# One-hot products spread over seven groups, and one tile of rows loaded row by row from two queues

## The chip, the cores and the metric

The kernel runs on one core of a Trainium2 chip. The metric is the device time of one execution in microseconds. The core has TensorE (matrix products), VectorE and ScalarE (elementwise work), GpSimd (here: gathers) and SyncE (here: transfers), each with an instruction queue of its own that is worked off in order.

## The reference

One graph layer over 6,250 nodes of 96 features and 100,000 edges that are sorted by destination, with 8 heads of 12:

```
Q, K, V = x Wq + bq, x Wk + bk, x Wv + bv          (nodes)
E       = edge_attr We + be                        (edges)
score   = exp(clip(sum_per_head(K[src] Q[dst] / sqrt(12) * E), -5, 5))
h       = segment_sum(V[src] score, dst) / (segment_sum(score, dst) + 1e-6)
out     = layernorm(x + h)
```

Everything is float32.

## The kernel before

**Tiling.** Edges are cut into 96 groups of 8 tiles of 128 edges and three shorter groups at the end (8, 4 and 2 tiles). Eight groups are a turn; twelve turns hold the 96 groups. Turn 0 and the end are written out, turns 1 to 10 are a loop whose body holds eight groups (engine_turns, line 214). A prologue computes K and V for all nodes into kv_table in DRAM (rows of 192 floats, 768 bytes) and Q into q_table.

**One group.** K and V rows of the sources come into kv[:, k], one of eight slots. GpSimd loads them by one indirect gather per tile (line 419), eight groups ahead; a slot is free when msg of the group that used it is done. Q rows are picked on TensorE by products with a 0/1 matrix (to_edges_q, line 467), out of a window of q_table that ScalarE's queue loads (load_windows, line 246). E comes from to_edges_e (481). VectorE multiplies (qk, line 1038; qke, 1047), sums per head (1056), clips, builds place, the 0/1 matrix of destinations (875), and, after ScalarE's Exp, msg (1071). TensorE adds place x msg and the rows carried from the group before in the bank psA (products, 539 and 542). ScalarE copies psA into accs, a ring of four (704), and SyncE stores it to acc_table (349).

**One-hot tiles.** From turn 1 on, four of the eight tiles of group 7 (PK = 7, PT0 = 4) aren't gathered. In groups 0 to 5 of the turn VectorE makes 49 one-hot matrices of node number against edge (make_onehots, line 897; 9 and five times 8, in a ring of 16), and TensorE multiplies each by three bfloat16 parts of x (pick_nodes, 493), 147 products into the bank ps_pick. In group 6 ScalarE copies the result (694), TensorE turns it into K and V (convert_picked, 505) and ScalarE copies these into kv[:, 7] (keep_picked, 657). The edge numbers come by a broadcast load of SyncE (339) and a cast on VectorE (903).

**Queues.** The order of each queue is written out by hand. SyncE's, per group (windows, line 325): read the store address into a register (value_load, 316), wait for the store before, wait for the copy of this group, store it. In group 5 of a turn it also loads xb and hb (359, 363) for the finished rows, and in group 6 it waits for hb, stores the output (322) and waits until that has landed (353). ScalarE's queue issues, after the two Exps of a group (weights, 685), the loads of rel, ea, the two query windows and idx of later groups. Both read addresses by the helper in load_windows: one load of all values into registers, a bounds check for each, then the transfers.

Of the kernel before, what the change touches and what calls it, by code (L numbers as in the profile page):

```python
# [4 lines left out]
P = 128  # L5
# [6 lines left out]
T = 8  # L12
# [24 lines left out]
PK, PT0 = 7, 4  # L37
PE_EDGES = (T - PT0) * P
OH, OH_FIRST = 16, 12
XP_CHUNKS = 5  # L40
OH_SHARE = (9, 8, 8, 8, 8, 8)
# [16 lines left out]
def gnn_program(nc, xT, ones, xrows, src, src_group, dst_group, dst_tile, eaT, w_node, w_edge, out):  # L58
# [10 lines left out]
    with ctx:  # L69
# [56 lines left out]

        idx = sb("idx", [P, U, T], i32)
# [68 lines left out]
        log_done, fin_done = sem("log_done"), sem("fin_done")  # L196
        x_in, x_hi, x_rest, x_mid, x_parts = sem("x_in"), sem("x_hi"), sem("x_rest"), sem("x_mid"), sem("x_parts")
# [12 lines left out]
        def onehots(k):  # L210

            return range(sum(OH_SHARE[:k]), sum(OH_SHARE[:k + 1])) if k < len(OH_SHARE) else range(0)

        def engine_turns(eng, body):

            for k in range(U):
                body(0, k, k)
            with eng.Fori(1, TURNS - 1) as r:  # L220
                for k in range(U):
                    body(r, k, U + k)
            for at in range(NB - U, NG + 1):
                body(at // U, at % U, at)

        def edge_pass(first):

            def pooled(at):

                return PT0 if first and U <= at < NB and at % U == PK else tiles(at)  # L230
# [24 lines left out]
            with nc.Block() as block:  # L255

                @block.sync
                def _(sp):
# [66 lines left out]
                    def windows(r, k, at):  # L325
# [9 lines left out]
                        if first and k == 3 and at + U < NB:  # L335
                            if at >= U:
                                sp.wait_ge(src_cast, r)
                                sp.sem_inc(stores_begun, 1)
                            sp.dma_start(src_wide[:], src_group[bass.ds(U * r + U + PK, 1), PT0 * P:GE]
                                         .broadcast_to([P, PE_EDGES])).then_inc(src_in, 16)  # L340
# [8 lines left out]
                        sp.dma_start(acc_table[bass.ds(base, P), :], accs[:, k % 4]).then_inc(acc_out, 16)  # L349
                        if first and k == CUT + 1 and at >= U:  # L350
                            batch_out(r)
                            sp.wait_ge(ob_out, 16 * r)
                            sp.sem_inc(ob_free, 1)
# [39 lines left out]
                def _(pool):  # L393
# [9 lines left out]
                    def gathers(r, k, at):  # L403

                        if at >= NG:
                            return
# [7 lines left out]
                        for t in range(pooled(at)):  # L414
                            sources = bass.IndirectOffsetOnAxis(ap=idx[:, k, t:t + 1], axis=0)
                            if first and at < XG:
                                pool.indirect_dma_start(xg[:, k, t], None, xrows, sources).then_inc(xg_in[k], 16)  # L417
                            else:
                                pool.indirect_dma_start(kv[:, k, t], None, kv_table, sources  # L419
                                                        ).then_inc(kv_in[k], 16)  # L420

                    engine_turns(pool, gathers)
                    for s in range(U):
                        groups = len(range(s, NG, U)) - (1 if first and s < XG else 0)
                        missing = (T - TAIL_TILES[s]) if s < len(TAIL_TILES) else 0
                        if first and s == PK:
                            missing = (T - PT0) * (TURNS - 1)
# [7 lines left out]
                def _(pe):  # L435
# [57 lines left out]
                    def pick_nodes(r, k):  # L493


                        if k == 0:
# [8 lines left out]
                    def convert_picked(r, half):  # L505

                        if half == 0:
                            pe.wait_ge(picked_up, r)
                        else:
                            pe.wait_ge(pconv_up, 2 * r)  # L510
# [76 lines left out]
                def _(act):  # L587
# [69 lines left out]
                    def keep_picked(r, half):  # L657

                        act.wait_ge(pconv_mm, 2 * r - 1 + half)
                        nc.scalar.activation(  # L660
                            kv[:, PK, PT0 + 2 * half:PT0 + 2 * half + 2],
# [23 lines left out]
                    def weights(r, k, at):  # L685
# [6 lines left out]
                        if first and U <= at < NB and k == PK - 1:  # L692
                            act.wait_ge(oh_used, NW * r + 1)
# [6 lines left out]
                        if 1 <= at <= NB:  # L700
                            if at >= 5:
# [3 lines left out]
                                                 ).then_inc(evac_done, 1)  # L705
                        if first and U <= at < NB:
# [4 lines left out]
                        if at < NG:  # L711
# [11 lines left out]
                            if first and U <= at < NB and k == PK - 1:  # L723
                                keep_picked(r, 0)
                                keep_picked(r, 1)
# [20 lines left out]
                def _(dve):  # L746
# [150 lines left out]
                    def make_onehots(r, k):  # L897


                        if k == 0:  # L900
# [103 lines left out]
                    def arithmetic(r, k, at):  # L1004
# [18 lines left out]
                        if first and U <= at < NB and k < len(OH_SHARE):  # L1023
# [191 lines left out]
```

## Time and profile before

| | |
|---|---|
| runs, median (lowest to highest) | 1039.92 us (1036.92 to 1046.69), 3 runs |
| the profiled execution: own time, span | 1039.9 us, 1038.0 us |
| TensorE: matmul busy, weight loads busy | 912.4 us (88%), 754.9 us (73%) |
| VectorE, GpSimd, ScalarE busy | 807.0 us (78%), 712.7 us (69%), 130.2 us (13%) |
| mean granted clock of TensorE | 0.882 of full |
| transfers | 128,527 packets, 176.77 MB |

The span runs from the first to the last instruction; the device time has a little more around it. Busy time leaves out register, branch, semaphore and transfer-issuing instructions: SyncE has no busy time at all by that count, and ScalarE's 13% says nothing of how full its queue is. These have to be read from the queues' own rows. A releaser is inferred from semaphore events, and "issue" stands for idle time in which an engine waited for nothing that the profile shows.

### The profile page before, as it was taken

What the parts mean: (1) busy time and instruction counts of PE and PEld (TensorE: products, weight loads), DVE (VectorE), ACT (ScalarE), POOL (GpSimd) and SP (SyncE); (2) the same over time, 40 slices, a digit from 0 to 9 for tenths busy, and PEclk for the clock granted to TensorE, in tenths of its full rate; (3) what the DMA queues carried; (4) which work ended last, traced back from release to release, by engine and by line L of the source; (5) the groups of instructions that cost most, each with busy time, mean ns of one, the idle gap of its engine ahead of it and who ended that gap; (6) DMA issues with size and microseconds to landing.
All of it is one profiled execution on the core that took longest, in us unless ns stands there. A gap on an engine that the chain in (4) does not pass through costs nothing.

```text
span 1038.0 us, 21281 instructions
## 1 busy us (share of the span) xinstructions
PE 912.4 (88%) x6103; PEld 754.9 (73%) x6103; DVE 807.0 (78%) x1514; ACT 130.2 (13%) x449; POOL 712.7 (69%) x745
## 2 busy tenths in 40 slices
PE   5984779979979979979979969979979979979984
PEld 5984777768768767768768758768768768767773
DVE  2434798977978976878978977977978978978875
ACT  2452220010110010010010010010010010010010
POOL 6776577777777776677777767777777777777000
PEclk9867667998998987998998988988989989989975
DMA  7789576676676675566675775775675675676341
GB/s 195 245 257 312 150 191 152 164 174 173 162 176 171 171 183 148 145 184 169 167 181 157 178 187 137 177 188 141 178 187 140 175 197 137 173 196 150 91 113 45
DMA packets 128527, 176.77 MB, mean 170 GB/s; under 512 B 73187, under 2 KB 88004, under 8 KB 128364
## 3 DMA queue, kind: packets, MB, share of 16 engines
q0 software_dynamic: 34912, 71.02, 27.3%
q10 hardware_dynamic: 66104, 68.44, 26.5%
q1 hardware_dynamic: 27476, 36.91, 11.3%
q8 instruction: 15, 0.25, 0.1%
q14 instruction: 20, 0.16, 0.0%
HBM read 156.34 MB, written 19.94 MB: 170 GB/s over the span
## 4 chain that ended last, share of the span: by engine, by line
PE 80%; DMA 9%; DVE 4%; ACTq 3%; issue 2%; ACT 0%; SPq 0%; PEld 0%; DVEq 0%
PE ps_pick L501 34%; PE psE L488 18%; PE psA L539 15%; DMA qwin<-q_table 7%; PE psQ L475 4%; PE psA L542 2%; DMA xt<-xT 2%; PE ps_pick L512 1%; ACTq L248 1%; PE psQ L459 1%; PE psE L447 1%; ACTq L251 1%; PE psA L571 1%; DVE qke L1047 1%; ACTq L243 1%
## 5 line engine op out<-in xcount | busy, mean ns | idle before, releaser
L419 POOL DMA_INDIRECT kv<-kv_table,idx x706 | 680.5, 964 | 239.5 <-issue 223.7
L501 PE MATMUL ps_pick<-xg,q_parts 128*96 128x512 bf16 x1221 | 283.3, 382 | 0.0
L488 PE MATMUL psE<-we,ea 97*128 97x96 f32 x1564 | 225.7, 305 | 1.4 <-DVE qke L1047 1.3
L539 PEld LDWEIGHTS psA<-msg,place 128*128 128x128 f32 x1564 | 215.4, 215 | 14.6 <-DVE place L875 4.7
L501 PEld LDWEIGHTS ps_pick<-xg,q_parts 128*96 128x96 bf16 x1221 | 149.1, 124 | 103.4 <-issue 2.7
L539 PE MATMUL psA<-msg,place 128*128 128x104 f32 x1564 | 216.9, 299 | 5.6 <-DVE msg L1071 5.5
L488 PEld LDWEIGHTS psE<-we,ea 97*128 97x128 f32 x1564 | 212.6, 218 | 2.1 <-issue 2.1
L875 DVE TENSOR_TENSOR place<-psI,rel_tile 128x1152 f32<-128x1152 f32 (+1 forms) x99 | 132.6, 1339 | 64.3 <-PE psA L542 63.6
L475 PE MATMUL psQ<-qwin,pick 126*128 126x96 bf16 x782 | 56.1, 221 | 91.7 <-DMA qwin<-q_table 89.0
L908 DVE TENSOR_SCALAR xg<-src_short,node_of 128x512 bf16<-128x512 int16 x407 | 128.2, 375 | 0.7 <-PE ps_pick L501 0.3
L1038 DVE TENSOR_TENSOR qk<-psQ,kv 128x768 f32<-128x768 f32 (+1 forms) x99 | 92.6, 936 | 42.9 <-PE psQ L475 27.4
L475 PEld LDWEIGHTS psQ<-qwin,pick 126*128 126x128 bf16 x782 | 49.1, 108 | 96.3 <-issue 67.7
L1047 DVE TENSOR_TENSOR qke<-psE,qk 128x768 f32<-128x768 f32 (+1 forms) x99 | 93.8, 947 | 32.4 <-PE psE L488 20.7
L704 ACT ACTIVATE accs<-psA 128x104 f32<-128x104 f32 x96 | 24.7, 257 | 684.1 <-PE psA L542 631.7
L1056 DVE TENSOR_REDUCE logit<-qke 128x64 f32<-128x768 f32 (+1 forms) x99 | 93.1, 941 | 8.3 <-DVE qke L1047 0.5
L1071 DVE TENSOR_TENSOR msg<-kv,psW 128x768 f32<-128x768 f32 (+1 forms) x99 | 92.5, 934 | 0.3 <-ACT psW L716 0.3
L501 PE MATMUL ps_pick<-xt,q_parts 128*96 128x512 bf16 x396 | 90.9, 379 | 0.0
L501 PEld LDWEIGHTS ps_pick<-xt,q_parts 128*96 128x96 bf16 x396 | 48.7, 123 | 36.8
L866 DVE TENSOR_SCALAR pick<-rel,query_id 126x1024 bf16<-126x1024 bf16 x99 | 47.8, 484 | 1.2 <-DMA rel<-rel_table 1.0
L908 DVE TENSOR_SCALAR xt<-src_short,node_of 128x512 bf16<-128x512 int16 x132 | 42.9, 384 | 0.0
L417 POOL DMA_INDIRECT xg<-xrows,idx x32 | 31.5, 986 | 13.5 <-issue 9.4
L542 PE MATMUL psA<-accs,place 128*128 128x104 f32 x192 | 39.8, 291 | 0.0
(139 smaller groups left out, 469.5 us busy)
## 6 DMA issues: line engine op xcount, KB each, us to landing
ea<-eaT ACTq DMA_DIRECT2D x97, 384.0 KB
rel<-rel_table ACTq DMA_DIRECT2D x96, 256.0 KB, 4.4
kv<-kv_table,idx POOLq DMA_INDIRECT x706
acc_table<-accs SPq DMA_DIRECT2D x97, 52.0 KB
qwin<-q_table ACTq DMA_DIRECT2D x194, 23.6 KB
hb<-acc_table SPq DMA_DIRECT2D x12, 260.0 KB, 3.3
q_table<-q_parts SPq DMA_DIRECT2D x4, 720.0 KB, 5.8
xb<-xrows SPq DMA_DIRECT2D x12, 240.0 KB, 2.8
```

Of the source, the lines that this page charges most:

```text
L419: pool.indirect_dma_start(kv[:, k, t], None, kv_table, sources).then_inc(kv_in[k], 16)
L475: last = nc.tensor.matmul(psQ[:, t % 2, t // 2 * D:(t // 2 + 1) * D], pick[0:QR, k % 2, t * P:(t + 1) * P], qwin[0:QR, k % 2, t // (T // 2 ...
L488: last = nc.tensor.matmul(psE[:, t % 2, t // 2 * D:(t // 2 + 1) * D], ea[:, k % 2, t * P:(t + 1) * P], we[:], start=True, stop=True)
L501: last = nc.tensor.matmul(ps_pick[0:D, 0:PE_EDGES], q_parts[:, t, s], onehot_of(t), start=(t == 0 and s == 0), stop=(t == NW - 1 and s == 2))
L539: last = nc.tensor.matmul(psA[:, 0:ML], place[:, s, t], msg[:, s, t], start=opens, stop=closes)
L542: last = nc.tensor.matmul(psA[:, 0:ML], place[:, s, T], accs[:, (k - 1) % 4], start=False, stop=(at < NB))
L875: nc.vector.tensor_tensor(place[:, k % 2, 0:np_], ps_ids.unsqueeze(1).broadcast_to([P, np_, P]), rel_tile[:, bass.ds(g * T1, np_)].unsquee ...
L908: nc.vector.tensor_scalar(onehot_of(t), src_short[:], node_of[:, t:t + 1], None, ALU.is_equal).then_inc(oh_made, 1)
L1038: nc.vector.tensor_tensor(qk[:, 0:nt].rearrange("p (t b) d -> p b t d", **by_bank), psQ[:, :, 0:nt // 2 * D].rearrange("p b (t d) -> p b t ...
L1047: nc.vector.tensor_tensor(qke[:, 0:nt].rearrange("p (t b) d -> p b t d", **by_bank), psE[:, :, 0:nt // 2 * D].rearrange("p b (t d) -> p b ...
L1056: nc.vector.tensor_reduce(logit[:, 0:nt * H], qke[:, 0:nt].rearrange("p t (h d) -> p (t h) d", h=H), AX.X, ALU.add).then_inc(logit_done, 1)
L1071: nc.vector.tensor_tensor(msg[:, s, 0:nt, 0:D].rearrange("p t (h d) -> p t h d", h=H), kv[:, k, 0:nt, D:2 * D].rearrange("p t (h d) -> p t ...
```

## The change

PK becomes 1: the tiles that aren't gathered are those of group 1 of each turn. Their one-hot matrices are made and multiplied in groups 1 to 7 of the turn before, seven a group in a ring of 14, and the conversion stands in group 0. One more tile of that group, tile 3, isn't gathered either: during groups 1 to 7 of the turn before, SyncE loads 84 of its 128 rows, twelve a group, and during groups 2 to 7 ScalarE's queue loads the other 44, seven or eight a group. Each row is a transfer of its own from kv_table, from an address in a register; the row numbers come by a small load to SBUF once a turn (row_idx). VectorE's qk of group 1 waits for both queues' rows. In turn 1, for which there are no one-hot products yet, group 1 gathers seven tiles; in the other turns three; the four tiles of group 97 all come from one-hot products. The rest of the diff moves counts and waits to these places.

```diff
 T1 = T + 1
 BATCH_STEPS = 14
 CUT = 5
-PK, PT0 = 7, 4
+PK, PT0 = 1, 4
 PE_EDGES = (T - PT0) * P
-OH, OH_FIRST = 16, 12
+OH, OH_FIRST = 14, 12
 XP_CHUNKS = 5
-OH_SHARE = (9, 8, 8, 8, 8, 8)
+OH_SHARE = 7
+RT = 3
+SP_ROWS, ACT_ROWS = 12, 44
 BATCH_PLACES = {(0, 2): (0,), (0, 4): (1,), (1, 0): (2,), (1, 4): (3,), (2, 0): (4,), (2, 2): (5,), (2, 4): (6,),
                 (3, 2): (7,), (3, 4): (8,), (4, 2): (9,), (4, 3): (10,), (4, 4): (11,), (4, 5): (12,), (5, 4): (13,)}
 LAST_SUMS = (9, 20)
...
             def pooled(at):
-                return PT0 if first and U <= at < NB and at % U == PK else tiles(at)
+                if not first or at < U or at % U != PK:
+                    return tiles(at)
+                if at < 2 * U:
+                    return T - 1
+                return PT0 - 1 if at < NB else 0
+
+            def load_rows(eng, r, first_row, rows, landed):
+
+
+                _, nodes = nc.values_load_multi_w_load_instructions(
+                    row_idx[0:1, 0, first_row:first_row + rows], engines=[eng.engine], min_val=0, max_val=NR - 1)
+                for n in range(rows):
+                    p = first_row + n
+                    eng.dma_start(kv[p:p + 1, PK, RT], kv_table[bass.ds(nodes[n], 1), :]).then_inc(landed, 16)
             def load_rel(eng, r, k):
         if at >= U:
             sp.wait_ge(src_cast, r)
             sp.sem_inc(stores_begun, 1)
-        sp.dma_start(src_wide[:], src_group[bass.ds(U * r + U + PK, 1), PT0 * P:GE]
-                     .broadcast_to([P, PE_EDGES])).then_inc(src_in, 16)
+        sp.dma_start(src_wide[:], src_picked[bass.ds(r + 1, 1), :].broadcast_to([P, PE_EDGES])
+                     ).then_inc(src_in, 16)
+    if first and k == 0 and at + U < NB:
+        if at >= U:
+            sp.wait_ge(row_in[1], 16 * ACT_ROWS * r)
+            sp.sem_inc(stores_begun, 1)
+        sp.dma_start(row_idx[0:1, 0], src_rows[bass.ds(r, 1), :]).then_inc(row_idx_in, 16)
     base = base_of(g)
     if at >= 1:
         sp.wait_ge(acc_out, 16 * g)
         sp.sem_inc(stores_begun, 1)
     sp.wait_ge(evac_done, g + 1)
     sp.dma_start(acc_table[bass.ds(base, P), :], accs[:, k % 4]).then_inc(acc_out, 16)
+    if first and k >= 1 and at + U < NB:
+        if k == 1:
+            sp.wait_ge(row_idx_in, 16 * (r + 1))
+            sp.sem_inc(stores_begun, 1)
+        load_rows(sp, r, SP_ROWS * (k - 1), SP_ROWS, row_in[0])
     if first and k == CUT + 1 and at >= U:
         batch_out(r)
         sp.wait_ge(ob_out, 16 * r)
...
         pool.wait_ge(kv_out, 16 * len(KV_CHUNKS))
     pool.wait_ge(idx_in[k], 16 * (r + 1))
     pool.sem_inc(gathers_begun, 1)
-    for t in range(pooled(at)):
+    for t in [t for t in range(tiles(at)) if (t != RT if pooled(at) == T - 1 else t < pooled(at))]:
         sources = bass.IndirectOffsetOnAxis(ap=idx[:, k, t:t + 1], axis=0)
         if first and at < XG:
             pool.indirect_dma_start(xg[:, k, t], None, xrows, sources).then_inc(xg_in[k], 16)
...
     def products(r, k, at):
         g = U * r + k
-        picks = first and U <= at < NB
+        converts = first and k == 0 and 2 * U <= at <= NB
+        if converts:
+            convert_picked(r, 0)
         if at + 1 < NG:
-            if picks and k == PK - 1:
-                convert_picked(r, 0)
             to_edges_q(r, k + 1, at + 1)
+        if converts:
+            convert_picked(r, 1)
+        if at + 1 < NG:
             to_edges_e(r, k + 1, at + 1)
-            if picks and k == PK - 1:
-                convert_picked(r, 1)
-            if picks and k < len(OH_SHARE):
-                pick_nodes(r, k)
+        if first and k >= 1 and U <= at < NB:
+            pick_nodes(r, k)
         if at < NG:
             s = k % 2
             pe.wait_ge(place_done, g + 1)
...
         leading_x(at - 2)
     if first and 3 <= at < 3 + XP_CHUNKS:
         middle_x(at - 3)
-    if first and U <= at < NB and k == PK - 1:
-        act.wait_ge(oh_used, NW * r + 1)
+    converts = first and k == 0 and 2 * U <= at <= NB
+    if converts:
+        act.wait_ge(oh_used, NW * r - NW + 1)
         nc.scalar.activation(x_edges[0:D], ps_pick[0:D, 0:PE_EDGES], ACT.Copy).then_inc(picked_up, 1)
     if first and at == NB:
         batch_square(r)
         act.wait_ge(sum_done, g)
         nc.scalar.activation(accs[:, (k - 1) % 4], psA[:, 0:ML], ACT.Copy
                              ).then_inc(evac_done, 1)
+    if converts:
+        keep_picked(r, 0, at)
+        keep_picked(r, 1, at)
     if first and U <= at < NB:
         if k == 3:
             batch_square(r)
...
         if at + U < NG and not (first and at < XG):
             act.dma_start(idx[:, k], src[bass.ds(g + U, 1)].rearrange("o p t -> (o p) t")
                           ).then_inc(idx_in[k], 16)
+        if first and k >= 2 and at + U < NB:
+            if k == 2:
+                act.wait_ge(row_idx_in, 16 * (r + 1))
+                act.sem_inc(rows_begun, 1)
+            shares = [ACT_ROWS * j // 6 for j in range(7)]
+            load_rows(act, r, 7 * SP_ROWS + shares[k - 2], shares[k - 1] - shares[k - 2], row_in[1])
     act.sem_inc(pconv_up, 1)
     engine_turns(act, weights)
...
         dve.wait_ge(conv_up, T // 2 * (k + 1))
     else:
         fills = r if first and k < XG else r + 1
-        if first and k == PK and at >= U:
-            dve.wait_ge(kv_in[k], 16 * (PT0 * r + T))
-            dve.wait_ge(pconv_up, 2 * r + 1)
+        if first and k == PK and U <= at < NB:
+            dve.wait_ge(row_in[0], 16 * 7 * SP_ROWS * r)
+            dve.wait_ge(row_in[1], 16 * ACT_ROWS * r)
+        if first and k == PK and U <= at < 2 * U:
+            dve.wait_ge(kv_in[k], 16 * (T - 1))
+        elif first and k == PK and at >= 2 * U:
+            if at < NB:
+                dve.wait_ge(kv_in[k], 16 * ((PT0 - 1) * r + T - PT0))
+            dve.wait_ge(pconv_up, 2 * r - 1)
         else:
             dve.wait_ge(kv_in[k], 16 * (T * fills - (T - nt)))
     by_bank = dict(b=2, t=nt // 2)
         dst_pad[g, :held] = dst[first_edge:first_edge + held]
         ea_pad[g, :held] = ea[first_edge:first_edge + held]
         first_edge += held
+    src_picked = np.zeros((TURNS, PE_EDGES), src.dtype)
+    for r in range(TURNS):
+        g = U * (r + 1) + PK
+        src_picked[r] = src_pad[g, :PE_EDGES] if g >= NB else src_pad[g, PT0 * P:]
     arrays = {
         "xT": xT,
         "ones": np.ones((1, NR), x.dtype),
         "xrows": xrows,
         "src": np.ascontiguousarray(src_pad.reshape(NG, T, P).transpose(0, 2, 1)),
-        "src_group": src_pad,
+        "src_picked": src_picked,
+        "src_rows": np.ascontiguousarray(src_pad[U + PK:NB:U, RT * P:(RT + 1) * P]),
         "dst_group": dst_pad,
         "dst_tile": np.ascontiguousarray(dst_pad.reshape(NG * T, P).T),
         "eaT": np.ascontiguousarray(ea_pad.transpose(0, 2, 1)),
```

## Rows read from the trace of the kernel before

**Rows 1.** Page, part 4: the chain that ended last, shares by engine.

```profile
PE 80%; DMA 9%; DVE 4%; ACTq 3%; issue 2%; ACT 0%; SPq 0%; PEld 0%; DVEq 0%
```

**Rows 2.** Timeline of ScalarE and VectorE: start us, us, engine, line, operation.

```profile
113.26 0.26 ACT L704 ACTIVATE accs<-psA 128x104 f32<-128x104 f32 x1 [8.21 <-PE psA L542]
...
133.03 0.95 DVE L1038 TENSOR_TENSOR qk<-psQ,kv 128x768 f32<-128x768 f32 x1
...
142.46 0.24 ACT L704 ACTIVATE accs<-psA 128x104 f32<-128x104 f32 x1
...
184.63 0.26 ACT L704 ACTIVATE accs<-psA 128x104 f32<-128x104 f32 x1 [8.79 <-PE psA L542]
...
956.20 0.26 ACT L704 ACTIVATE accs<-psA 128x104 f32<-128x104 f32 x1 [8.79 <-PE psA L542]
```

**Rows 3.** Windows of a turn and of its stall: busy us by engine, clock, DMA.

```profile
399.40:477.90 78.50, 72.55 (x493) 57.64 (x492) 61.95 (x115) 6.77 (x30) 56.43 (x59) 0.91 0.62 161
...
467.60:475.40 7.80, 7.73 (x42) 7.76 (x43) 5.08 (x12) 0.00 (x0) 5.97 (x7) 0.50 0.65 191
```

**Rows 4.** Timeline of ScalarE and its queue in one group with one-hot products.

```profile
418.96 0.26 ACT L704 ACTIVATE accs<-psA 128x104 f32<-128x104 f32 x1 [8.79 <-PE psA L542]
422.80 0.36 ACTq L734 DMA_DIRECT2D idx<-src  x1
428.29 0.26 ACT L704 ACTIVATE accs<-psA 128x104 f32<-128x104 f32 x1 [8.79 <-PE psA L542]
```

**Rows 5.** The chain in order of time, one group: start us, us.

```profile
411.69 5.18 PE ps_pick L501 x24
```

**Rows 6.** Page, part 5: the gathers, busy and mean, idle and its releaser.

```profile
L419 POOL DMA_INDIRECT kv<-kv_table,idx x706 | 680.5, 964 | 239.5 <-issue 223.7
```

**Rows 7.** Waits of SyncE's queue: total us, times, longest.

```profile
SPq L349 <- ACT accs L704: 408.8, 86, 11.9
...
SPq L353 <- DMA out<-ob: 60.7, 11, 7.6
...
SPq L347 <- DMA hb<-acc_table: 27.1, 12, 3.3
```

**Rows 8.** Instructions of lines 248 and 251, SyncE's: ns minimum/median/maximum.

```profile
L248 SPq FUSED_REGOPS  x4: 152/156/184, 75.1 to 77.9; - x4
L248 SPq SEQ_ASSERT  x4: 18/18/32, 75.4 to 78.1; - x4
L248 SPq TENSOR_LOAD <-qbase_int x2: 669/700/731, 74.4 to 76.8; - x2
L251 SPq FUSED_REGOPS  x4: 42/42/48, 75.7 to 78.7; - x4
L251 SPq MOVE qwin<-q_table x4: 29/29/29, 75.8 to 78.8; - x4
L251 SPq DMA_DIRECT2D qwin<-q_table x4: 322/358/410, 75.8 to 78.8; - x4
```

**Rows 9.** Instructions of lines 316, 349 and 265: one value, two shapes of transfer.

```profile
L316 SPq TENSOR_LOAD <-base_int x99: 261/276/480, 90.3 to 1012.6; - x99
L349 SPq DMA_DIRECT2D acc_table<-accs x96: 332/338/393, 91.5 to 1011.2; - x96
L265 SPq DMA_DIRECT2D xt<-ones x1: 273/273/273, 1.8 to 1.8; - x1
```

**Rows 10.** Timeline of SyncE's queue, query windows of groups 0 and 1.

```profile
75.84 3.31 SPq L251 DMA_DIRECT2D qwin<-q_table  x4
```

**Rows 11.** Transfers: count, KB each, median us from issue to landing.

```profile
xlast<-xrows SPq DMA_DIRECT2D x3, 48.0 KB, 2.4
```

**Rows 12.** Timeline of TensorE: products before, the stall, products after it.

```profile
454.06 1.93 PE L539 MATMUL psA<-msg,place 128*128 128x104 f32 x16
...
467.67 0.80 PE L475 MATMUL psQ<-qwin,pick 126*128 126x96 bf16 x8 [5.95 <-DMA qwin<-q_table]
...
471.76 3.63 PE L539 MATMUL psA<-msg,place 128*128 128x104 f32 x16
```

More of the change, by code:

```diff
@@ L55, in lap, with gnn_program @@
     return (U // ring) * r + k // ring + 1
-def gnn_program(nc, xT, ones, xrows, src, src_group, dst_group, dst_tile, eaT, w_node, w_edge, out):
+def gnn_program(nc, xT, ones, xrows, src, src_picked, src_rows, dst_group, dst_tile, eaT, w_node, w_edge, out):
     f32, bf16, i32 = mybir.dt.float32, mybir.dt.bfloat16, mybir.dt.int32
@@ L125, in gnn_program @@
         x_edges = xt[0:DA, NR - PE_EDGES:NR]
+        row_idx = sb("row_idx", [1, 2, P], i32)
         idx = sb("idx", [P, U, T], i32)
@@ L196, in gnn_program @@
         log_done, fin_done = sem("log_done"), sem("fin_done")
+        rows_begun = sem("rows_begun")
+        row_idx_in, row_in = sem("row_idx_in"), [sem("row_in_sp"), sem("row_in_act")]
         x_in, x_hi, x_rest, x_mid, x_parts = sem("x_in"), sem("x_hi"), sem("x_rest"), sem("x_mid"), sem("x_parts")
@@ L210, in onehots @@
         def onehots(k):
-            return range(sum(OH_SHARE[:k]), sum(OH_SHARE[:k + 1])) if k < len(OH_SHARE) else range(0)
+            return range(OH_SHARE * (k - 1), OH_SHARE * k)
         def engine_turns(eng, body):
-            for k in range(U):
-                body(0, k, k)
-            with eng.Fori(1, TURNS - 1) as r:
+            for at in range(2 * U):
+                body(at // U, at % U, at)
+            with eng.Fori(2, TURNS - 1) as r:
                 for k in range(U):
-                    body(r, k, U + k)
+                    body(r, k, 2 * U + k)
             for at in range(NB - U, NG + 1):
@@ L403, in gathers @@
                     def gathers(r, k, at):
-                        if at >= NG:
+                        if at >= NG or pooled(at) == 0:
                             return
@@ L426, in _ @@
                         if first and s == PK:
-                            missing = (T - PT0) * (TURNS - 1)
+                            missing = T * groups - (T - 1) - (PT0 - 1) * (TURNS - 2)
                         pool.wait_ge(kv_in[s], 16 * (T * groups - missing))
@@ L493, in pick_nodes @@
                     def pick_nodes(r, k):
-                        if k == 0:
+                        if k == 1:
                             pe.wait_ge(pconv_up, 2 * r - 1)
@@ L507, in convert_picked @@
                         if half == 0:
-                            pe.wait_ge(picked_up, r)
+                            pe.wait_ge(picked_up, r - 1)
                         else:
-                            pe.wait_ge(pconv_up, 2 * r)
+                            pe.wait_ge(pconv_up, 2 * r - 2)
                         for j in range(2):
@@ L655, in middle_x, with keep_picked @@
                                              ).then_inc(x_mid, 1)
-                    def keep_picked(r, half):
-                        act.wait_ge(pconv_mm, 2 * r - 1 + half)
+                    def keep_picked(r, half, at):
+                        act.wait_ge(pconv_mm, 2 * r - 3 + half)
+                        t0 = (PT0 if at < NB else 0) + 2 * half
                         nc.scalar.activation(
-                            kv[:, PK, PT0 + 2 * half:PT0 + 2 * half + 2],
+                            kv[:, PK, t0:t0 + 2],
                             ps_pick[:, 0:4 * D].rearrange("p (j f) -> p j f", j=2), ACT.Copy).then_inc(pconv_up, 1)
@@ L722, in weights @@
                                                  ACT.Exp).then_inc(wt_done, 1)
-                            if first and U <= at < NB and k == PK - 1:
-                                keep_picked(r, 0)
-                                keep_picked(r, 1)
                         if at + 3 < NG:
@@ L897, in make_onehots @@
                     def make_onehots(r, k):
-                        if k == 0:
+                        if k == 1:
                             dve.wait_ge(oh_used, NW * r - NW + 1)
@@ L1022, in arithmetic @@
                                 batch_step(n, r)
-                        if first and U <= at < NB and k < len(OH_SHARE):
+                        if first and U <= at < NB and k >= 1:
                             make_onehots(r, k)
```

## The prediction

> **What bounds the kernel now.** I read the chain of waits first. TensorE holds 80% of it and transfers 9% [rows 1]; no gather stands in it. The pace comes next, from the times at which ScalarE copies the sums of a turn's group 1 out of psA (line 704): group 1 at 113.26, group 9 at 184.63, group 89 at 956.20 [rows 2]. So turn 0 takes 71.4 us from group 1 to group 9, each of the ten later turns (956.20 - 184.63) / 10 = 77.2, and from the copy of group 89 to the end of the 1038.0 span 81.8 remain. The program's own time for this execution is 1039.9, 1.9 above the span, and equals the median of the runs shown.
>
> Inside a turn, the windows show TensorE busy 72.6 of 78.5 us [rows 3]. A group with one-hot products takes 9.3 us, from the copy at 418.96 to that at 428.29 [rows 4]; 24 products are 5.18 of it [rows 5]. GpSimd runs beside it almost without rest: 706 gathers, 680.5 busy and 239.5 idle, 1.30 us each, the idle part nearly all "issue", not a wait for another engine [rows 6]. Sixty a turn are 78 us by that mean, so GpSimd is as full as TensorE, yet nobody waits for its data. ScalarE's queue is free for about 5 us a group: its last issue ends 4.2 us after the copy, and the next copy comes at 9.3 [rows 4]. SyncE seems the idlest: it waits 408.8 us in all for those copies [rows 7]. That is where the change puts its load.
>
> **What is taken away.** From turn 2 on, group 1 gathers 3 tiles where group 7 gathered 4; with one tile of group 9 and the four of group 97, 55 gathers are left out where 44 were: 11 fewer, 11 x 1.30 = 14 us of GpSimd. No wait ends on a gather now, so this is worth nothing by itself. TensorE's 147 products a turn stay 147: 21 in each of seven groups, 5.18 x 21 / 24 = 4.53 each. Moving the conversion to group 0 and the integer cast to group 1 moves the same instructions. All this lies on engines which, by the sum below, wait once a turn for rows; that wait, about 28 us, covers it, and without it these parts are worth what the first rival gives.
>
> **What is added to a queue.** For each batch of rows an engine reads the row numbers into registers by one load, checks each, and issues one transfer each. The same helper does this now for two values in load_windows. A check is a register operation (152 ns) and an assert (18); a transfer needs an address operation (42), a move (29) and the issue [rows 8]. The issue of a 128-partition transfer takes 338 and of a one-partition one 273 [rows 9]; I take 273, the shape of a row. The gaps: SyncE's four issues for two groups span 3.31 us [rows 10]; four issues (4 x 0.36), a load (0.70), two checks (0.34) and three preparations (0.21) are 2.69 of that [rows 8], and the other 0.62 over 14 instructions are 0.04 each. One row: 0.152 + 0.018 + 0.042 + 0.029 + 0.273 + 5 x 0.04 = **0.71 us**. With gaps of 0.03 and a slightly cheaper issue it is 0.65, my low end.
>
> The load of twelve values is not in the trace. One value takes 0.28 [rows 9], two take 0.70 [rows 8]. Twelve cost at least 0.70, if only the form is dear; at most 0.70 + 10 x 0.42 = 4.9, if each costs what the second did. I take 0.07 for each further value, a register move with its gap, since the two-value form is the nearest row and a form that is dear once explains its jump: **1.4 us**. The Trainium skill, "Runtime: NRT & Kernel Launch", section "Instruction fetch mechanics", gives about 200 ns a register for register loads even in bulk; that would make it 2.7 and the time below 1448 us. One value at 0.28 agrees with it roughly, the second at 0.42 doesn't, and no row here shows twelve.
>
> **Where it lies.** SyncE works in order. In each of groups 1 to 7 it loads the store address, waits for the copy of that group and issues the store: 0.28 + 0.17 + 0.41 named [rows 8, 9], and with its other small instructions and the gaps 1.4 us. Only then come the 12 rows: 12 x 0.71 + 1.4 = 9.9. So a group costs SyncE 11.3 us and the others 9.3 or less: it falls behind and hardly waits for a copy until its seventh block is out. Behind those rows stand its next store, xb, hb, the output and the next one-hot sources. And VectorE's qk of the next group 1 now waits for all 84 rows. There is the loop:
>
> - 84 rows x 0.71 = 59.6
> - seven loads x 1.4 = 9.8
> - seven groups x 1.4 of its present work = 9.8; the one-hot sources, xb, hb and the output at about 0.53 each, two loads of the cut at about 0.6 and a few waits' instructions = 3.6
> - two waits that stay, because little or nothing is issued between issue and wait: hb 27.1 / 12 = 2.3 and the output 60.7 / 11 = 5.5 [rows 7], together 7.8
> - back to the start: the last row lands (2.4, as xlast does [rows 11]); from qk to the copy of a group without one-hot products 9.4 (133.03 to 142.46 [rows 2]), one batch step more in group 1 (0.7), products at the lower clock (1.7), hand-overs 0.4: 14.6
>
> The clock's term: after the present stall of TensorE, 5.95 us, the granted clock is 0.50 of full, the 1.2 GHz level [rows 3, 12], and sixteen products took 3.63 there against 1.93 before [rows 12].
>
> Sum: **105.2 us a turn** where 77.2 were; 98.6 in turn 0, which has no output (its issue and wait, 6.6). ScalarE's 44 rows (44 x 0.71 and six loads of about 1.05, 37.5) fit into 105 beside its present work; with SyncE's loop gone, they'd be the second rival. GpSimd needs 59 x 1.30 = 77, hidden too. What sits behind VectorE's new wait is everything: qke, msg, the next one-hots, and so TensorE.
>
> The total: 113.3 + 98.6 + 10 x 105.2 + 81.8 = 1345.7 of span, **1348 us** with the 1.9. At the low ends (0.65 a row, 0.70 a load, 11.5 for the way back at the full clock) the loop is 92.2 and the time 1205; with 4.9 a load it is 129.7 and 1617.
>
> **Rivals.**
> 1. *The rows are hidden, and the change gains.* If SyncE's rows fitted into its 408.8 us of waiting, GpSimd's 59 gathers would set the pace, 1.30 less a turn, and a shorter stall at the turn's end could make it 2.2: 1040 - 11 x 2.2 = 1016 us. It decides if a row costs under (77.2 - 13.4 - 7.8 - 14.6) / 84 = 0.49 us, loads included. For it: the waiting time and the stall are real [rows 7, 12]. Against it: check, address and issue alone are 0.51 without gaps. Chance 0.10: 0.07 faster, 0.03 same. The Trainium skill, "DMA: Bandwidth & Descriptors", section "Issuing engines are not separate DMA queues", says that the sequencer's time to start a transfer is usually small beside the transfer; by that rule this rival would be the case. Here the trace has 0.51 beside a landing of 2.4, but 84 times in a row.
> 2. *ScalarE sets the pace.* If SyncE kept up, ScalarE's block would be 4.2 + 7.3 x 0.71 + 1.05 = 10.4 in groups 2 to 7; with 9.3 at most for groups 0 and 1 a turn is 81, the time 1040 + 11 x 4 = 1084, slower. It decides only where SyncE's loop is under 81. Chance 0.04.
> 3. *Dear loads*: over 0.24 for each further value, the loop above 117, 1480 to 1617 us. Only the jump from one value to two speaks for it. Chance 0.07.
>
> **The numbers.** The loop with loads between 0.7 and 3.1 has 0.79: 1348 us, range 1205 to 1480, which leaves out the three rivals, 0.21. A measurement of this kernel tells about 1% from no change; faster 0.07 and same 0.03 come from the first rival, slower 0.90 is the rest.
>
> **What would show it.** The copies of groups 9, 17 and so on should lie about 105 us apart. VectorE's qk should wait some 20 to 30 us, eleven times, for kv rows that SyncE issued; SyncE's waits for copies should shrink to about one a turn, while its hb and output waits stay. GpSimd should now wait for msg. The twelve-value load and the one-row issue will each have a duration of their own. If the copies are 75 us apart and SyncE still waits for each of them, the price of a row was wrong; if SyncE is behind but qk doesn't wait for its rows, the loop was.

## The result, and the profile after

The change makes the kernel slower: 1340.0 us against 1039.9 us, medians of ten runs each, a ratio of 1.288 with a 95% interval of 1.283 to 1.293. The profiled execution took 1338.8 us, its span 1335.6. Ratios here and below are taken from undisturbed executions alone, medians from all, so the two can differ a little.

The chain of waits of the changed kernel, shares by engine, and the gathers (page, parts 4 and 5), which answer to [rows 1, 6]:

```profile
SPq 27%; PE 19%; ACTq 19%; issue 18%; DMA 13%; DVE 3%; ACT 1%; DVEq 0%
...
L447 POOL DMA_INDIRECT kv<-kv_table,idx x695 | 664.0, 955 | 554.6 <-issue 281.3
```

TensorE held 80% of the chain before; now SyncE's queue leads it with 27%, TensorE and ScalarE's queue follow with 19% each, and the two queues held 0% and 3% there. GpSimd's eleven gathers are gone and its idle time has grown from 239.5 to 554.6 us.

The copies of the sums of group 1, group 9, groups 49, 56 and 57, and group 89 (timeline of ScalarE; line 704 is now 735), which answer to [rows 2]:

```profile
110.66 0.26 ACT L735 ACTIVATE accs<-psA 128x104 f32<-128x104 f32 x1 [9.21 <-PE psA L571]
...
207.72 0.26 ACT L735 ACTIVATE accs<-psA 128x104 f32<-128x104 f32 x1 [10.09 <-PE psA L571]
...
730.03 0.26 ACT L735 ACTIVATE accs<-psA 128x104 f32<-128x104 f32 x1 [10.00 <-PE psA L571]
...
809.65 0.26 ACT L735 ACTIVATE accs<-psA 128x104 f32<-128x104 f32 x1 [6.49 <-PE psA L571]
...
835.76 0.26 ACT L735 ACTIVATE accs<-psA 128x104 f32<-128x104 f32 x1 [10.09 <-PE psA L571]
...
1255.84 0.26 ACT L735 ACTIVATE accs<-psA 128x104 f32<-128x104 f32 x1 [9.86 <-PE psA L571]
```

Turn 0 takes 97.1 us, and each later turn (1255.84 - 207.72) / 10 = 104.8. In the turn from group 49 to group 57, seven steps take 79.6 us and the last, from group 56 to group 57, 26.1. What stands in that last step is VectorE's qk of group 57 (timeline of VectorE, idle time and its releaser in brackets):

```profile
821.45 0.96 DVE L1081 TENSOR_TENSOR qk<-psQ,kv 128x768 f32<-128x768 f32 x1 [14.47 <-DMA kv<-kv_table]
```

SyncE's queue in the same turn (timeline; issues only, so the loads and checks before each twelve rows are the gaps):

```profile
741.48 0.38 SPq L372 DMA_DIRECT2D acc_table<-accs  x1
745.88 4.83 SPq L248 DMA_DIRECT2D kv<-kv_table  x12
751.30 0.35 SPq L357 DMA_DIRECT2D src_wide<-src_picked  x1
752.88 0.37 SPq L372 DMA_DIRECT2D acc_table<-accs  x1
...
785.70 0.35 SPq L391 DMA_DIRECT2D hb<-acc_table  x1
793.15 0.36 SPq L372 DMA_DIRECT2D acc_table<-accs  x1
797.87 4.78 SPq L248 DMA_DIRECT2D kv<-kv_table  x12
803.66 0.38 SPq L340 DMA_DIRECT2D out<-ob  x1
810.51 0.37 SPq L372 DMA_DIRECT2D acc_table<-accs  x1
814.90 4.85 SPq L248 DMA_DIRECT2D kv<-kv_table  x12
```

The last of 84 rows is issued at 819.75, and qk starts 1.7 us later. From the end of a store's issue (741.86) to the end of its twelve rows (750.71) pass 8.85 us. The two long stretches without an issue are the waits for hb (to 793) and for the output (804 to 810).

SyncE's waits, which answer to [rows 7], and VectorE's and GpSimd's own:

```profile
SPq L372 <- ACT accs L735: 156.5, 28, 13.0
SPq L370 <- DMA hb<-acc_table: 70.9, 12, 6.9
SPq L381 <- DMA out<-ob: 47.9, 11, 5.7
```

```profile
POOL kv L447 <- DMA idx<-src: 262.1, 32, 23.1
...
DVE qk L1081 <- DMA kv<-kv_table: 127.0, 9, 14.8
...
DVE qk L1081 <- issue: 29.4, 2, 15.6
```

SyncE waits for copies 28 times where it did 86 times; VectorE waits eleven times, once per turn with rows, 156 us in all. GpSimd waits for the numbers of its sources, which ScalarE's late queue loads.

The instructions of a row (lines 244 and 248; ns minimum, median, maximum):

```profile
L244 SPq FUSED_REGOPS  x924: 147/147/166, 112.5 to 1235.4; - x185
L244 SPq SEQ_ASSERT  x924: 18/18/23, 112.7 to 1235.6; - x185
L244 SPq TENSOR_LOAD <-row_idx x77: 755/789/898, 111.6 to 1231.8; - x77
L244 ACTq TENSOR_LOAD <-row_idx x66: 747/1739/1975, 114.2 to 1212.2; - x66
...
L248 SPq DMA_DIRECT2D kv<-kv_table x924: 224/228/314, 115.7 to 1240.4; - x185
```

And the windows of that turn, before the wait, in it, and after it (busy us of TensorE, weight loads, VectorE, ScalarE, GpSimd; clock; DMA):

```profile
730.00:809.60 79.60, 66.70 (x427) 53.53 (x424) 52.19 (x98) 6.08 (x27) 45.63 (x48) 0.85 0.56 142
809.60:825.20 15.60, 2.35 (x15) 2.19 (x16) 3.51 (x6) 0.26 (x1) 7.57 (x8) 0.50 0.22 58
825.20:835.70 10.50, 10.50 (x55) 7.50 (x54) 8.64 (x18) 0.40 (x2) 2.84 (x3) 0.73 0.31 88
```

TensorE does 2.35 us of work in the 15.6 us of the wait, and the granted clock there is 0.50, the 1.2 GHz level.

### The profile page after: what moved, and what is told of

Read it like the earlier page. It is cut to its first block, busy times and chain, and to the rows that moved or that the text cites. A ratio compares the mean times of both kernels' runs of the same rounds, so it can differ in the third digit from the quotient of the medians.

```text
span 1335.6 us, 28349 instructions
## 1 busy us (share of the span) xinstructions
PE 1005.5 (75%) x6103; PEld 818.9 (61%) x6103; DVE 804.3 (60%) x1514; ACT 127.1 (10%) x449; POOL 696.6 (52%) x734
## 4 chain that ended last, share of the span: by engine, by line
SPq 27%; PE 19%; ACTq 19%; issue 18%; DMA 13%; DVE 3%; ACT 1%; DVEq 0%
SPq L248 12%; SPq L244 10%; PE ps_pick L529 7%; ACTq L244 6%; DMA hb<-acc_table 6%; ACTq L248 5%; PE psE L516 4%; DMA out<-ob 3%; PE psA L568 2%; ACTq L266 2%; ACTq L269 2%; SPq L372 2%; DMA xt<-xT 1%; SPq L334 1%; DMA kv<-kv_table 1%
## 5 line engine op out<-in xcount | busy, mean ns | idle before, releaser
L447 POOL DMA_INDIRECT kv<-kv_table,idx x695 | 664.0, 955 | 554.6 <-issue 281.3
L529 PE MATMUL ps_pick<-xg,q_parts 128*96 128x512 bf16 x1419 | 353.4, 408 | 0.0
L529 PEld LDWEIGHTS ps_pick<-xg,q_parts 128*96 128x96 bf16 x1419 | 187.0, 134 | 138.2 <-issue 32.0
L516 PE MATMUL psE<-we,ea 97*128 97x96 f32 x1564 | 256.3, 332 | 5.5 <-DVE qke L1090 5.2
L516 PEld LDWEIGHTS psE<-we,ea 97*128 97x128 f32 x1564 | 244.0, 244 | 9.0 <-issue 8.8
L503 PE MATMUL psQ<-qwin,pick 126*128 126x96 bf16 x782 | 60.5, 232 | 210.1 <-DVE qk L1081 145.1
L945 DVE TENSOR_SCALAR xg<-src_short,node_of 128x512 bf16<-128x512 int16 x473 | 141.4, 367 | 0.4
L540 PE MATMUL ps_pick<-wn,xt 97*128 97x192 f32 x88 | 34.7, 546 | 70.3 <-ACT xt L725 70.3
L540 PEld LDWEIGHTS ps_pick<-wn,xt 97*128 97x128 f32 x88 | 24.1, 311 | 73.5 <-ACT xt L725 72.0
L529 PE MATMUL ps_pick<-xt,q_parts 128*96 128x512 bf16 x198 | 48.1, 379 | 0.0
L445 POOL DMA_INDIRECT xg<-xrows,idx x32 | 31.9, 998 | 14.1 <-issue 9.5
```

The lines of the kernel that those rows point to most:

```text
L503: last = nc.tensor.matmul(psQ[:, t % 2, t // 2 * D:(t // 2 + 1) * D], pick[0:QR, k % 2, t * P:(t + 1) * P], qwin[0:QR, k % 2, t // (T // 2 ...
L516: last = nc.tensor.matmul(psE[:, t % 2, t // 2 * D:(t // 2 + 1) * D], ea[:, k % 2, t * P:(t + 1) * P], we[:], start=True, stop=True)
L529: last = nc.tensor.matmul(ps_pick[0:D, 0:PE_EDGES], q_parts[:, t, s], onehot_of(t), start=(t == 0 and s == 0), stop=(t == NW - 1 and s == 2))
L945: nc.vector.tensor_scalar(onehot_of(t), src_short[:], node_of[:, t:t + 1], None, ALU.is_equal).then_inc(oh_made, 1)
```

## The experiments

Theory A is the prediction's: SyncE's in-order loop sets the turn. Its rivals: ScalarE's full queue does (B), the move of the one-hot work costs by itself (C), the 1,408 small transfers as such slow the rest (D). The turn below is always the mean distance of the copies from group 9 to group 89. The experiments ran on several chips, with the kernel before beside them at 1033.8 to 1044.9 us (medians); so times of different experiments can be compared to about 1%.

### Without the rows (spread_only, spread_again)

Tile 3 goes back to GpSimd and both row loads go out:

```diff
-                    return T - 1
-                return PT0 - 1 if at < NB else 0
+                    return T
+                return PT0 if at < NB else 0
...
-                            load_rows(sp, r, SP_ROWS * (k - 1), SP_ROWS, row_in[0])
...
-                            load_rows(act, r, 7 * SP_ROWS + shares[k - 2], shares[k - 1] - shares[k - 2], row_in[1])
```

> Tile 3 of the group is gathered by GpSimd again, no row loads in either queue; the one-hot products stay spread over groups 1 to 7. Theory A (SyncE's in-order loop of 84 rows, two waits and the way back sets the turn at 105.6 us) and theory B (ScalarE's full queue sets it as well): the whole loss goes with the rows, a turn is 74 to 78 us, the time 1010 to 1050 us. Theory C (moving the conversion to group 0 and the cast to group 1 costs by itself): above 1070 us.

Measured: 1017.3 us, ratio to before 0.978 (0.965 to 0.991). The whole loss goes with the rows, and C is out: the other half of the change is a gain. It was measured once more:

> The kernel without row loads once more (tile 3 gathered, one-hot products over groups 1 to 7), for a tighter interval and beside the three others: 1005 to 1025 us, a ratio of 0.97 to 0.985, if the first measurement holds.

Measured: 1010.0 us, **ratio 0.972 (0.965 to 0.979)**. This version beats both kernels. Its copies of groups 1, 9 and 89:

```profile
110.41 0.26 ACT L725 ACTIVATE accs<-psA 128x104 f32<-128x104 f32 x1 [8.10 <-PE psA L561]
...
172.78 0.26 ACT L725 ACTIVATE accs<-psA 128x104 f32<-128x104 f32 x1 [6.60 <-PE psA L561]
...
929.82 0.26 ACT L725 ACTIVATE accs<-psA 128x104 f32<-128x104 f32 x1 [11.27 <-PE psA L561]
```

Against [rows 2], 9 us of the 28 us of span come from turn 0 (62.4 against 71.4: its last step but one, from group 7 to group 8, held 27 of the one-hot products and took 14.1 us before, and holds none and takes 5.0 now) and 15 from the ten turns (75.7 against 77.2); the rest lies before group 1 and after group 89. What shortens the ten turns was not tested.

### The price of a row (no_check)

```diff
-                    row_idx[0:1, 0, first_row:first_row + rows], engines=[eng.engine], min_val=0, max_val=NR - 1)
+                    row_idx[0:1, 0, first_row:first_row + rows], engines=[eng.engine], min_val=0, max_val=NR - 1,
+                    skip_runtime_bounds_check_because="...")
```

> The row loads without the bounds check of each value (a register operation of 147 ns and an assert of 18, with gaps 0.23 to 0.245 us a row); everything else as in the changed kernel. Theory A: SyncE's loop loses 84 x 0.24 = 20 us a turn, 105.6 to 85.5, the time about 1340 - 11 x 20 = 1120 us. Theory B alone (ScalarE's queue sets the turn): 44 x 0.23 = 10 us a turn, about 1230 us. Theory D (the 1,408 small transfers themselves, not their issue, slow the rest): no change, 1340 us.

Measured: 1131.6 us, 208 less than the changed kernel, with every transfer still there. D, as the reason for the whole loss, is out. B alone would have left 1230. The copies of groups 9 and 89 give a turn of 85.1 where A said 85.5:

```profile
193.16 0.26 ACT L736 ACTIVATE accs<-psA 128x104 f32<-128x104 f32 x1 [10.53 <-PE psA L572]
...
1044.60 0.26 ACT L736 ACTIVATE accs<-psA 128x104 f32<-128x104 f32 x1 [9.04 <-PE psA L572]
```

### One queue's rows at a time (no_sp_rows, no_act_rows)

In each, one queue's call of load_rows and VectorE's wait for it are taken out (in the second, SyncE's wait before it loads new row numbers also changes, from the landing of ScalarE's rows to a count of turns):

```diff
-                            load_rows(sp, r, SP_ROWS * (k - 1), SP_ROWS, row_in[0])
...
-                                dve.wait_ge(row_in[0], 16 * 7 * SP_ROWS * r)
```

> SyncE's 84 rows a turn are left out (those rows of the tile keep old values) and VectorE doesn't wait for them; ScalarE's 44 stay. Theory A: the loop is gone and ScalarE's queue sets the turn: its copies of groups 1 to 8 are 79.6 us apart now, with some 10 us for the next group 89.6, the time 1340 - 11 x 16 = 1164 us; the second rival as the prediction priced it gave 1084. Theory B: the same 1164 to 1200. Theory D: two thirds of the transfers gone, two thirds of the loss gone, 1140 us, with SyncE's work of no account.

Measured: 1166.0 us, a turn of 89.3. So with ScalarE's rows alone a turn is 12 us longer than in the kernel before (13.6 longer than without any rows), as its copies in the changed kernel said and not the 4 that the prediction's second rival gave. A and B forecast the same here, so this run doesn't tell them apart.

```diff
-                            load_rows(act, r, 7 * SP_ROWS + shares[k - 2], shares[k - 1] - shares[k - 2], row_in[1])
...
-                                dve.wait_ge(row_in[1], 16 * ACT_ROWS * r)
```

> ScalarE's 44 rows a turn are left out (old values stay there), SyncE's 84 stay. Theory A: SyncE still needs about 87 to 90 us from the copy of group 1 to its last row, then the landing and 12 us: a turn of 100 to 104, the time 1280 to 1325 us. Theory B: ScalarE's queue paced the groups, so the time falls below 1240 us. Theory D: a third of the loss goes, 1240 us.

Measured: 1279.1 us, a turn of 99.7. A holds: 239 of the 300 us lost stay with SyncE's rows alone, and B, below 1240, fails. The two costs don't add (126 + 239 is more than 300): ScalarE's rows are worth 5.1 us a turn here (104.8 to 99.7), 13.6 by themselves. The reading is that ScalarE's lateness mostly hides in the wait for SyncE, and the waits agree with it: VectorE's wait for rows grows, since the groups before it are quicker, 204.7 us with its second row below against 156:

```profile
DVE qk L1078 <- DMA kv<-kv_table: 185.1, 10, 19.6
...
DVE qk L1078 <- issue: 19.6, 1, 19.6
```

### A wait in the loop (late_out)

```diff
                             batch_out(r)
-                            sp.wait_ge(ob_out, 16 * r)
-                            sp.sem_inc(ob_free, 1)
...
+                        if first and k == 0 and at >= 2 * U:
+                            sp.wait_ge(ob_out, 16 * (r - 1))
+                            sp.sem_inc(ob_free, 1)
```

> The changed kernel, but SyncE's wait for the output to land stands in group 0 of the next turn, not right behind its issue in group 6; everything else the same. Theory A (SyncE's loop sets the turn): the wait of 5.3 us leaves the loop, 105.6 to 100.3 us a turn, the time about 1340 - 10 x 5.3 = 1285 us. Theory B (ScalarE's full queue sets the turn): no change, 1340 us.

Measured: 1289.2 us, a turn of 99.7. A wait on a queue that looked idle before was worth 50 us here.

### Where a batch starts (act_aligned)

```diff
-                            shares = [ACT_ROWS * j // 6 for j in range(7)]
+                            shares = [0, 8, 16, 24, 32, 40, 44]
```

> ScalarE's 44 rows as 8, 8, 8, 8, 8 and 4, so that each load of row numbers starts at a multiple of four; before they were 7, 7, 8, 7, 7, 8. If the 1.7 to 2.0 us of ScalarE's loads, against 0.79 us for SyncE's twelve, come from where the load starts, each falls to about 0.8 us and ScalarE's queue has 4 to 5 us a turn less; if they come from the engine or the count, they stay. Theory A: SyncE's loop is as it was, 1325 to 1340 us. Theory B: 1340 - 11 x 4.5 = 1290 us.

Measured: 1309.9 us, a turn of 102.1: between A and B. ScalarE's loads of row numbers, and SyncE's waits beside them:

```profile
L244 ACTq TENSOR_LOAD <-row_idx x66: 488/738/878, 116.2 to 1184.1; - x66
```

```profile
SPq L370 <- DMA hb<-acc_table: 60.0, 12, 7.8
SPq L381 <- DMA out<-ob: 31.8, 11, 4.1
```

The loads fall from 1.74 to 0.74 us (median). This edit changes the start and the length of a batch together, but the changed kernel has both apart. In the turn shown above, ScalarE's six loads are of 7, 7, 8, 7, 7 and 8 values from numbers 84, 91, 98, 106, 113 and 120. The first, third and sixth are (trace of the changed kernel):

```profile
L244 ACTq TENSOR_LOAD <-row_idx x1: 1165/1165/1165, 734.4 to 734.4; - x1
...
L244 ACTq TENSOR_LOAD <-row_idx x1: 1967/1967/1967, 755.8 to 755.8; - x1
...
L244 ACTq TENSOR_LOAD <-row_idx x1: 765/765/765, 789.2 to 789.2; - x1
```

Eight values take 1.97 us from number 98 and 0.77 from number 120, on the same engine: the start counts. Seven from number 84, a multiple of four, take 1.17, and the other three sevens 1.74 to 1.76: the length counts too.

That the turn gets 2.7 us shorter was not A's forecast. SyncE's two waits are shorter by (70.9 - 60.0) / 12 + (47.9 - 31.8) / 11 = 2.4 us, which is nearly all of it: it still is SyncE's loop, but its waits depend on what ScalarE does. For hb the last section shows what its wait goes with.

### Work or deadline (unawaited)

SyncE's rows go to a spare tile that nobody reads, tile 3 is gathered, ScalarE's rows are left out:

```diff
-                    eng.dma_start(kv[p:p + 1, PK, RT], kv_table[bass.ds(nodes[n], 1), :]).then_inc(landed, 16)
+                    eng.dma_start(spare[p:p + 1], kv_table[bass.ds(nodes[n], 1), :]).then_inc(landed, 16)
```

> SyncE issues its 84 rows a turn at the same places, but into a spare tile that no engine reads; tile 3 of the group is gathered by GpSimd, ScalarE's 44 rows are left out. So nobody waits for a row, and only SyncE's in-order work stands before its stores. Theory A in full (the work by itself is too long for a turn, stores come late and the ring of four copies holds ScalarE): a turn of about 90 us, 1040 + 11 x 13 = 1180 us. If only the deadline of the rows mattered (VectorE's wait at group 1), the time is that of the kernel without rows, 1015 to 1040 us.

Measured: 1178.5 us, a turn of 90.9. Nobody waits for a row, and still 138 us are lost: SyncE's work by itself is longer than a turn. SyncE hardly waits for a copy any more, and ScalarE waits for SyncE:

```profile
SPq L373 <- ACT accs L741: 12.1, 3, 6.1
```

```profile
ACT accs L741 <- DMA row_idx<-src_rows: 94.7, 8, 14.1
...
ACT accs L741 <- DMA acc_table<-accs: 57.2, 10, 8.1
```

Only the second of these two is the wait that the expectation names, for stores and the ring of copies. The first and larger is ScalarE's wait in group 2 for the row numbers, which it no longer uses but still waits for, and which SyncE loads late. Either way SyncE is the one that is waited for; how much would have been lost without the wait for row numbers was not tried.

### What the sixtieth gather is worth (no_rows)

As without the rows, but tile 3 is left out altogether.

> As the kernel without row loads, but tile 3 of group 1 is left out altogether (old values stay in it): 59 gathers a turn and no price for the sixtieth tile. It bounds what the row loads could have brought at best. If GpSimd's gathers (60 x 1.25 = 75 us a turn) set the turn without rows: 11 x 1.25 = 14 us less, about 1003 us. If TensorE's and VectorE's chain sets it: no change, 1017 us.

Measured: 1018.3 us, ratio 0.985 (0.980 to 0.990); with the gather it was 1010.0 on the same chip. Taking eleven gathers off GpSimd brings nothing, even for free: the turn is 75.5 against 75.7, and the 7 us by which the profiled execution is behind at group 9 lie before the copy of that group, the first that lacks the tile; no run gives a reason for them. So the part of the change that cost 300 us had nothing to win.

### Cheaper rows and earlier windows (light, light_windows, spread_windows)

light joins the edits of no_check, late_out and act_aligned:

> The changed kernel with all 128 rows, but cheaper to issue: no bounds check of the row numbers, ScalarE's batches starting at multiples of four, and the output's wait in group 0 of the next turn. SyncE's block of a group is 0.8 + 12 x 0.43 + 1.6 = 7.6 us, ScalarE's 4.3 + 0.75 + 8 x 0.41 = 8.3, both under the 8.7 of a group. Theory A: no queue falls behind; what is left of the loop is copy of group 1 to copy of group 7 (53 us), the seventh block (8), landing (1.7) and the way back (12 to 14): 75 to 77 us a turn, the time 1015 to 1045 us. Theory D (the small transfers by themselves slow the rest): above 1080 us.

Measured: 1096.5 us, a turn of 81.9: a miss by 5 us a turn. SyncE's queue at the end of a turn, and qk after it:

```profile
660.37 0.38 SPq L376 DMA_DIRECT2D acc_table<-accs  x1
661.77 5.23 SPq L249 DMA_DIRECT2D kv<-kv_table  x12
```

```profile
670.37 0.96 DVE L1085 TENSOR_TENSOR qk<-psQ,kv 128x768 f32<-128x768 f32 x1 [6.12 <-DMA kv<-kv_table]
```

The expectation had left out SyncE's wait for hb (44.0 / 12 = 3.7 us a turn here), and the rows land 3.4 us after the last issue (667.0), not 1.7. The loop is the same one, only shorter. But the time also lies above the 1080 us that was D's sign, so that the small transfers slow something by themselves isn't excluded. All 1,408 are still there, and the kernel without them takes 1010.0, so at most 86 us of the loss can be theirs, and at most 65 by the next run.

The next two have this edit of ScalarE's queue, besides the address check of the windows left out:

```diff
-                        if at + 3 < NG:
-                            load_rel(act, r, k + 3)
                         if at + 2 < NG:
-                            load_ea(act, r, k + 2)
                             load_windows(act, r, k + 2)
+                        if at + 3 < NG:
+                            load_rel(act, r, k + 3)
+                        if at + 2 < NG:
+                            load_ea(act, r, k + 2)
```

> As the one before, and ScalarE's queue also issues the query windows ahead of rel and ea and reads their addresses without the bounds check: its block is 7.8 us. Theory A: the same loop over SyncE's seventh block, 1010 to 1045 us, within 15 us of the kernel before it; below 1000 us only if ScalarE's block still set the turn there.

Measured: 1074.6 us, 22 less than light and outside the forecast; which of its two edits brings that stays open.

> No row loads, tile 3 gathered, one-hot products over groups 1 to 7 (1017 us), and besides ScalarE's queue issues the two query windows of a group before rel and ea and reads their addresses without the bounds check, so that they are issued about 1.2 us earlier. If TensorE's wait for them at the end of a turn (3.4 us in the trace without rows) is what a turn still loses, it shrinks to about 2 us with a smaller loss at the lower clock: 11 x 1.5 to 2.5 = 17 to 27 us less, 990 to 1000 us. If GpSimd's 60 gathers of 1.25 us (75 us a turn) set the turn, it stays at 1010 to 1020 us.

Measured: 1023.1 us, ratio 0.985 (0.979 to 0.990), no gain over the version without this edit. The expectation offered GpSimd's gathers as the reason for that; no_rows rules it out. The traces show another: the wait moved. TensorE's wait for the windows (first line, spread_again) is down to one of 7.9 us, but ea, which is now issued after them, comes too late instead (second line, spread_windows), and its transfers hold 19% of the chain, where the windows held 11%:

```profile
PE psQ L493 <- DMA qwin<-q_table: 67.7, 27, 13.4
```

```profile
PE psE L507 <- DMA ea<-eaT: 48.8, 38, 3.2
```

## Why the prediction was right

**The bound** moved where it said: into SyncE's queue, and from there to qk of the next group 1. The rivals fell one by one: the rows are not hidden (a row with its share of the load is 8.85 / 12 = 0.74 us, where the first rival needed under 0.49), dear loads did not come, and ScalarE's queue sets the turn when SyncE's rows are gone; beside them its rows are worth 5.1 us a turn.

**The sum**, per turn: 105.2 forecast, 104.8 measured (105.7 in the turn shown); turn 0 98.6 and 97.1. Its terms were less exact than their sum:

- Rows and loads: 59.6 + 9.8 = 69.4 forecast, 7 x 8.85 = 62.0 measured (the seven blocks of the turn shown, 8.84 to 9.44 each, add up to 63.3; the 1.3 would come off the last term). A one-partition issue from a table row takes 0.228 us, not 0.273, and the load of twelve 0.79, not 1.4. The lower bound given for that load, that only the form is dear, was nearest.
- SyncE's waits: 7.8 forecast, 70.9 / 12 + 47.9 / 11 = 10.3 measured. hb was taken over at 2.3; it is 5.9. That this wait stays as it was, because little or nothing is issued between issue and wait, was wrong: it goes with the moment at which hb is issued (last section).
- The way back: 14.6 forecast; 1.7 for landing and 14.3 from qk (821.45) to the copy (835.76), 16.0 measured. The landing was mis-sized by 0.7, and the low clock lasts through the wait (0.50) and beyond (0.73).
- Own work: 13.4 forecast; what remains of 104.8 is 16.5, which was not read row by row.

So -7.4, +2.5, +1.4 and +3.1 nearly cancel, and the closeness of 1348 to 1340 is luck. The range is what this method earns.

**What was wrong.** qk's wait was forecast as 20 to 30 us; it is 14.2 (156 / 11). The step that failed is "ScalarE's 44 rows fit": they fit into 105 us, but six groups get 10.5 to 13.3 us long instead of 9.3, so the groups use up much of the time in which qk would have waited. The price of that queue was too low. Its loads are part of it: the six of the turn shown took 9.1 us in all and not 6.3. But the run with ScalarE's rows alone has a turn of 89.3 where the second rival had 81, so 2.8 of 8 are explained; the two groups without rows, put at 9.3 at most, took 10.4 and 11.0 there on average. GpSimd was to wait for msg; it waits for idx, behind the same queue. And the spread of the one-hot products was put down as moving the same work; by itself it is worth 2.8%, a third of it in turn 0. That 11 gathers are worth nothing was right.

**The two rules of the Trainium skill.** "Runtime: NRT & Kernel Launch", section "Instruction fetch mechanics", some 200 ns a register, said there with the runtime's own register loads in mind: twelve values in 0.79 us are 66 ns each, so it doesn't hold for SyncE's loads; ScalarE's seven in 1.74 are 249 ns each, near to it, and its eight in 0.77 are 96. "DMA: Bandwidth & Descriptors", section "Issuing engines are not separate DMA queues", the sequencer's time is usually small beside the transfer. For one row that holds: its issue with its register work is (8.85 - 0.79) / 12 = 0.67 us, and the last row lands 1.7 us after it. But the rows are issued one behind the other, and taking a third of the 0.67 away without touching a transfer gave back 208 us.

## What to carry to other kernels

An engine whose data units are idle may have no free queue: add up register operations, checks, moves, issues and the waits that stand in the queue, and compare them with the period. A transfer per row costs what its issue costs, times the rows, in order, ahead of everything behind it. Before paying to unload a busy engine, leave its work out once: if nothing gets faster, it wasn't the bound.

## What the runs showed of the hardware that was not expected

**A load of row numbers into registers depends on where it starts and on how many it reads.** From a multiple of four, four values take 0.50 us, eight 0.74 and, on SyncE, twelve 0.79; seven take 1.17. ScalarE's batches that start elsewhere take 1.74 for seven and 1.97 for eight.

**A large transfer lands late when another is issued with it.** In the changed kernel hb, 260 KB, took 7.2 us (median) from issue to landing, and 3.3 before:

```profile
hb<-acc_table SPq DMA_DIRECT2D x12, 260.0 KB, 7.2
```

The twelve rows ahead of it on SyncE's queue suggest themselves as the reason, but they aren't. Without the bounds check the same rows stand there and SyncE's waits for hb are short (first line, no_check); with SyncE's rows to a spare tile they are shorter still (second, unawaited); without any rows and with the earlier windows they are long (third, spread_windows):

```profile
SPq L371 <- DMA hb<-acc_table: 30.6, 12, 3.6
```

```profile
SPq L371 <- DMA hb<-acc_table: 25.9, 12, 3.2
```

```profile
SPq L366 <- DMA hb<-acc_table: 65.4, 12, 6.9
```

What they go with is ScalarE's load of ea, 384 KB. In the turn shown of the changed kernel hb is issued at 785.70 and ea at 785.80:

```profile
785.80 0.34 ACTq L261 DMA_DIRECT2D ea<-eaT  x1
```

Over all fourteen traces (before, after and the twelve experiments), where hb was issued from 0.3 us ahead of an ea to 2.2 us behind it, SyncE waited 4.3 to 7.8 us (median 6.0, 60 waits); where it was 1 us or more ahead or 4 us or more behind, 1.7 to 5.0 (median 2.7, 76 waits). No run moves hb by itself, and what the two transfers share is not shown. So a slower queue elsewhere can lengthen a wait in this one by moving the moment of an issue, and that is a term that a sum of prices doesn't have.
